# A transformer layer on eight cores: transposes by DMA, values computed in their own pair of heads, wider retrieval cells

### What does this kernel compute?

```python
# x: (4, 2048, 2048); M = 4 memories; 16 heads of 128
q, k, v = x @ w_q.T, x @ w_k.T, x @ w_v.T
sigma = elu(q) + 1
a_mem = einsum('bsd,mde->mbse', sigma, memories)
raw = einsum('bsd,md->mbs', sigma, memory_norms)
w = softmax(raw.mean(-1), axis=0)                       # over the memories
mem_out = einsum('mbse,mb->bse', a_mem / clip(raw, 1e-6)[..., None], w)
local = causal_attention(q, k, v)                       # softmax(q k^T / sqrt(128)) v, per head
x = layernorm(x + (g * mem_out + (1 - g) * local) @ w_o.T)    # g = sigmoid(gate)
# FFN: activations to 8 bits per row, weights to {-1, 0, 1} by mean(|w|)
h = relu(bitlinear(x, w_up)) ** 2                       # w_up: (4096, 2048)
x = layernorm(x + bitlinear(h, w_down))                 # w_down: (2048, 4096)
```

### What does the change do?

The transposes of the softmax weights, of the quantized x and of the quantized up values leave TensorE; SyncE issues them as DMA transposes from SBUF to SBUF, one per step, per block of x and per quarter of a block of up values. An output cell now follows five steps after its scores instead of three, with four softmax buffers instead of three and three buffers of turned weights instead of two. The values of a pair are made in the first eight steps of that pair, the keys of the next in its last eight; in the last eight steps of the last pair and behind them the first 13 retrieval cells are made. Cells go round four PSUM banks instead of two. A retrieval cell has 512 columns (two memories by 256), with an accumulator in SBUF, and five memory buffers of 16 KB a partition replace two of 32 KB. The first four q units are interleaved over eighths of x, and all units of the first 512 tokens come ahead of the next 512. Half of the sums of weight magnitudes go to ScalarE and all are done by step 16 of attention; 68 half pieces of ternary weights are made in the steps after, and 30 whole ones beside the retrieval; none are left for the up projection. Tiles move in SBUF to make room. The diff, cut to its core:

```diff
-QUNITS = ([(oc, 0) for oc in range(4)] + [(oc, 1) for oc in range(4)]
-          + [(oc, lc) for oc in range(4, NCK) for lc in (0, 1)]
+QUNITS = ([(oc, 0) for oc in range(NCK)] + [(oc, 1) for oc in range(NCK)]
           + [(oc, lc) for oc in range(NCK) for lc in (2, 3)])
 NQ = len(QUNITS)
+FIRST = 4
+QB = 6
+NSIG = 6
 NPAIR = 8
 NSTEP = 16 * NPAIR
-MAG_Q, MAG_KV = 32, 20
+LAG = 5
+NTAIL = NSTEP + LAG
+R0 = 16 * 7 + 8
...
+    cells = [("k", 0, n) for n in range(8)]
+    turned_in = 0
+    for step in range(NTAIL):
+        p, u = divmod(step, 16)
+        if p < NPAIR and u < 8:
+            cells += [("v", p, u), ("v", p, 8 + u)]
+        elif p < NPAIR - 1:
+            cells += [("k", p + 1, u - 8)]
+        else:
+            cells += [("r", turned_in // 8, turned_in % 8)]
+            turned_in += 1
+        if step == 16:
+            cells.append(("w", 0, 0))
+        if step == 18:
+            cells.append(("w", 1, 0))
+        if step % 2 and step >= LAG:
+            cells.append(("o", (step - LAG) // 2, 0))
...
+HALF_STEPS = [step for step in range(20, 112) if step % 8 < 6]
+NH = len(HALF_STEPS) // 2 * 2
+HALF_STEPS = HALF_STEPS[:NH]
+NA = 64 - NH // 2
...
-            query_weights(0)
-            chunk(0)
-            for oc in range(1, 4):
+            for oc in range(FIRST):
                 query_weights(oc)
+            chunk(0, 8)
+            query_weights(4)
             g.dma_start(mntb[:], mnB.ap()).then_inc(mn_in, 16)
-            chunk(1)
-            for oc in range(4, NCK):
+            for oc in range(5, NCK):
                 query_weights(oc)
-            chunk(2)
-            chunk(3)
-            for p in range(NPAIR):
-                if p:
-                    g.wait_ge(ac_mm, CELL["k", p - 1, 7] + 1)
-                else:
-                    g.wait_ge(q_mm, 32 + 4)
+            for lc in (1, 2, 3):
+                chunk(lc, 4)
...
+            def memory(i):
+                for half in range(2):
+                    c0, c1 = half * 4096, half * 4096 + 4096
+                    g.dma_start(membuf[i % 5][:, c0:c1], memB.ap()[i * 128:(i + 1) * 128, c0:c1]
+                                ).then_inc(mem_in[i % 5], 16)
...
+            def weights_turned(step):
+                i, half = divmod(step, 2)
+                j = step % 8
+                n = 128 * (j + 1)
+                sy.wait_ge(n_v, step + 1)
+                if i >= 3:
+                    sy.wait_ge(ac_mm, CELL["o", i - 3, 0] + 1)
+                dst = pt[i % 3][:, 0:(j + 1) * 512].rearrange("p (s c) -> p s c", c=256)
+                sy.dma_start_transpose(dst[:, :, half * 128:(half + 1) * 128], pp[step % 4][:, 0:2 * n]
+                                       ).then_inc(pt_in[step % 6], 16)
...
+            sy.wait_ge(wa_st[1], 16 * (NA // 2))
+            for b in range(8):
+                sy.wait_ge(xq_v, b + 1)
+                sy.dma_start_transpose(xqT[:, b * D:(b + 1) * D].rearrange("p (s c) -> p s c", c=128), xq[b % 2][:]
+                                       ).then_inc(xt_in[b % 2], 16)
+            for n in range(32):
+                ss, k = divmod(n, 4)
+                sy.wait_ge(rq_v, n + 1)
+                sy.dma_start_transpose(rqT[ss][:, k * 1024:(k + 1) * 1024].rearrange("p (s c) -> p s c", c=128),
...
+            for e in range(8):
+                t.wait_ge(x0_in[e], 16)
+                for n in range(FIRST):
+                    if e == 0:
+                        t.wait_ge(wq_in[n], 16)
+                    for dc in (2 * e, 2 * e + 1):
+                        mm = t.matmul(ps[n][:, 0:CH], wq[n][:, dc * 128:(dc + 1) * 128],
+                                      xTb[:, dc * CH:(dc + 1) * CH], start=(dc == 0), stop=(dc == NCK - 1))
+                    if e == 7:
+                        mm.then_inc(q_mm, 1)
...
+                if n >= QB:
+                    t.wait_ge(q_ev, n - QB + 1)
...
-                if i >= 2:
-                    t.wait_ge(ac_ev, i - 1)
-                return ps[4 + i % 2]
+                if i >= 4:
+                    was = CELLS[i - 4]
+                    if was[0] == "r":
+                        t.wait_ge(r_v, was[1] * 8 + was[2] + 1)
+                    else:
+                        t.wait_ge(ac_ev, ACT_CELL[was] + 1)
+                return ps[4 + i % 4]
...
+            def retrieved(i, ss):
+                t.wait_ge(mem_in[i % 5], 32 * (i // 5 + 1))
+                if i == 0 and ss == 0:
+                    t.wait_ge(sig_in, 256)
+                dst = free_cell(("r", i, ss))
+                for dc in range(NCK):
+                    mm = t.matmul(dst, sigT[dc][:, ss * 128:(ss + 1) * 128],
+                                  membuf[i % 5][:, dc * 512:(dc + 1) * 512],
+                                  start=(dc == 0), stop=(dc == NCK - 1))
+                mm.then_inc(ac_mm, 1)
...
-            def weights_turned(step):
-                n = 128 * (step % 8 + 1)
-                t.wait_ge(n_v, step + 1)
-                for b, s0, s1 in pieces_of[step]:
-                    if b >= 2:
-                        t.wait_ge(pt_ev, b - 1)
-                    for s_ in range(s0, s1):
-                        c0 = (s_ % 2) * n + (s_ // 2) * 128
-                        mm = t.transpose(psb[6 + b % 2][:, (s_ - s0) * 128:(s_ - s0 + 1) * 128],
-                                         pp[step % 3][:, c0:c0 + 128], idb[:])
-                    mm.then_inc(tb_mm, 1)
...
                 p = h // 2
-                step = 2 * i + 1
-                t.wait_ge(pt_ev, piece_end[step])
+                turned_in(t, 2 * i)
+                turned_in(t, 2 * i + 1)
...
-            for step in range(NSTEP + 2):
+            early = 0
+            for step in range(NTAIL):
                 p, u = divmod(step, 16)
                 if step < NSTEP:
                     scored(step)
-                if p < NPAIR - 1:
-                    if u < 8:
-                        keys(p + 1, u)
-                    else:
-                        values(p + 1, 2 * u - 16)
-                        values(p + 1, 2 * u - 15)
-                if 1 <= step <= NSTEP:
-                    weights_turned(step - 1)
-                if step % 2 and step >= 3:
-                    outputs((step - 3) // 2)
-            t.wait_ge(pt_ev, piece_end[-1])
-            t.wait_ge(swred_v, 1)
-            t.matmul(ps[6][0:1, 0:1], pm[:, 0:1], onecf[:, 0:1], start=True, stop=True)
-            t.matmul(ps[6][0:1, 1:2], pm[:, 1:2], onecf[:, 0:1], start=True, stop=True).then_inc(swsum_mm, 1)
-            t.wait_ge(sig_in, 256)
-            t.wait_ge(p_s, NSTEP)
+                if p < NPAIR and u < 8:
+                    values(p, u)
+                    values(p, 8 + u)
...
-                    if step >= 3:
-                        s.wait_ge(tb_mm, piece_end[step - 3])
-                    s.activation(pp[step % 3][:, 0:2 * n].rearrange("p (w c) -> p w c", w=2), scores(step), AF.Exp,
+                    if step >= 4:
+                        turned_in(s, step - 4)
+                    s.activation(pp[step % 4][:, 0:2 * n].rearrange("p (b w c) -> p w b c", w=2, c=128),
+                                 scores(step).rearrange("p w (b c) -> p w b c", c=128), AF.Exp,
                                  bias=nmax[:, step % 4:step % 4 + 1], accum_out=den[:, step % 4:step % 4 + 1]
...
+            def ternary_b(i):
+                thr = thrup if i < 64 else thrdn
+                v.wait_ge(wb_in[i % 2], 16 * (i // 2 + 1))
+                if i:
+                    v.wait_ge(tb_v, i)
...
+            def combined(n):
+                i, ss = divmod(n, 8)
+                bank = ps[4 + CELL["r", i, ss] % 4]
+                a = acc[:, ss * 256:(ss + 1) * 256]
+                if i % 2 == 0:
+                    v.wait_ge(r_s, (i // 2) * 8 + ss + 1)
+                    v.scalar_tensor_tensor(a, bank[:, 256:512], coefb[:, ss * M4 + 1:ss * M4 + 2], a,
+                                           ALU.mult, ALU.add).then_inc(r_v, 1)
+                else:
+                    v.wait_ge(ac_mm, CELL["r", i, ss] + 1)
+                    v.wait_ge(r_v, n - 7)
+                    vset(v.scalar_tensor_tensor(a, bank[:, 0:256], coefb[:, ss * M4 + 2:ss * M4 + 3], a,
+                                                ALU.mult, ALU.add))
+                    et = i // 2
+                    if et >= 2:
+                        v.wait_ge(t_mm, 2 * et - 2)
+                    v.scalar_tensor_tensor(mtok[et % 2][:, ss * 256:(ss + 1) * 256], bank[:, 256:512],
+                                           coefb[:, ss * M4 + 3:ss * M4 + 4], a, ALU.mult, ALU.add
+                                           ).then_inc(r_v, 1)
...
+            for step in range(NTAIL + 1):
                 c = step % 4
-                v.wait_ge(s_mm, step + 1)
-                v.tensor_reduce(nmax[:, c:c + 1], scores(step), AX.XY, ALU.max, negate=True).then_inc(mx_v, 1)
-                if step:
+                if step < NSTEP:
```

(145 more changed lines are left out.)

608 lines of the change are left out of this document (274 added, 334 removed).

### What does the profiler show before the change?

The page is one execution under the profiler, slowest core; times in us unless marked ns, Lnnn a source line. Parts: engine busy times, 40 slices in busy tenths (PEclk is TensorE's granted clock), DMA queues, the critical chain, the costliest instruction groups (busy, mean ns, idle before and its releaser), DMA issues.

```text
span 2103.2 us, 35804 instructions; the slowest of 8 cores (2081.0 to 2103.2 us)
## 1 busy us (share of the span) xinstructions
PE 1961.1 (93%) x13786; PEld 1268.7 (60%) x13786; DVE 1018.5 (48%) x1536; ACT 676.2 (32%) x1085; POOL 81.2 (4%) x154
## 2 busy tenths in 40 slices
PE   3999999999999999965999998999699999999998
PEld 1444465866767767744887877788444444444443
DVE  1335536656656533443354555454266877742222
ACT  1333323656655666654101100101033322321000
POOL 3000000000000000020000000001100000000000
PEclk9999999999999999987999999999899999999999
DMA  9928457544454211075298878988553656552200
GB/s 159 182 61 213 151 147 203 132 132 123 120 148 123 62 36 26 2 164 118 57 206 180 184 179 176 202 200 178 104 202 139 206 148 186 173 192 99 81 41 40
DMA packets 70866, 287.68 MB, mean 137 GB/s; under 512 B 8491, under 2 KB 18860, under 8 KB 53676
## 3 DMA queue, kind: packets, MB, share of 16 engines
q0 software_dynamic: 20576, 121.66, 28.4%
q1 hardware_dynamic: 50124, 163.73, 25.9%
HBM read 323.13 MB, written 37.75 MB: 172 GB/s over the span
## 4 chain that ended last, share of the span: by engine, by line
PE 73%; DMA 15%; DVE 5%; issue 3%; ACT 2%; POOL 0%; DVEq 0%; SPq 0%; ACTq 0%; POOLq 0%
PE ps_all L648 11%; PE ps_all L496 11%; PE ps_all L730 10%; PE ps_all L713 10%; PE ps_all L525 9%; PE ps_all L515 9%; DMA wstA<-wupB 7%; PE ps_all L582 3%; PE ps_all L567 3%; PE ps_all L597 3%; DMA swst<-wupB 2%; DMA yb<-x_own 1%; DMA wstA<-wdnB 1%; DMA wos<-woB 1%; DMA mntb<-mnB 1%
## 5 line engine op out<-in xcount | busy, mean ns | idle before, releaser
L648 PE MATMUL ps_all<-membuf,sigT 128*128 128x256 bf16 x4096 | 462.7, 277 | 30.8 <-DVE mtok L1007 30.8
L648 PEld LDWEIGHTS ps_all<-membuf,sigT 128*128 128x128 bf16 x4096 | 405.5, 99 | 84.8 <-issue 32.7
L942 DVE TENSOR_REDUCE nmax<-ps_all 128x1 f32<-128x256 f32 (+7 forms) x128 | 173.8, 1358 | 291.4 <-PE ps_all L570 291.4
L496 PE MATMUL ps_all<-xTb,wq 128*128 128x512 bf16 x1024 | 228.8, 382 | 32.2 <-DMA mntb<-mnB 32.2
L525 PE MATMUL ps_all<-vw,xTb 128*128 128x256 bf16 x2048 | 232.9, 273 | 0.0
L515 PE MATMUL ps_all<-xTb,kw 128*128 128x512 bf16 x1024 | 231.8, 380 | 0.0
L713 PE MATMUL ps_all<-wup,xqT 128*128 128x512 fp8e4 x1024 | 226.1, 379 | 0.0
L730 PE MATMUL ps_all<-wdn,rqT 128*128 128x512 fp8e4 x1024 | 221.7, 379 | 0.5 <-DMA wdn<-wdn 0.5
L525 PEld LDWEIGHTS ps_all<-vw,xTb 128*128 128x128 bf16 x2048 | 198.0, 98 | 22.1
L496 PEld LDWEIGHTS ps_all<-xTb,wq 128*128 128x128 bf16 x1024 | 98.0, 98 | 154.1 <-issue 42.2
L801 ACT ACTIVATE pp<-ps_all,nmax 128x256 bf16<-128x256 f32 (+7 forms) x128 | 156.2, 1220 | 107.0 <-DVE nmax L942 106.8
(11 more groups left out here) (137 smaller groups left out, 1618.8 us busy)
## 6 DMA issues: line engine op xcount, KB each, us to landing
swst<-wupB SPq DMA_DIRECT2D x64, 512.0 KB, 5.3
swst<-wdnB SPq DMA_DIRECT2D x64, 512.0 KB, 3.6
membuf<-memB POOLq DMA_DIRECT2D x32, 1024.0 KB, 28.4
wstA<-wupB SPq DMA_DIRECT2D x32, 1024.0 KB, 9.8
wstB<-wdnB SPq DMA_DIRECT2D x48, 512.0 KB, 4.2
wq<-wqB POOLq DMA_DIRECT2D x16, 512.0 KB, 49.9
xTb<-xB POOLq DMA_DIRECT2D x16, 512.0 KB, 56.1
kw<-wkB POOLq DMA_DIRECT2D x8, 1024.0 KB, 10.4
```

The source lines that it names most:

```text
L496: mm = t.matmul(ps[n % 4][:, 0:CH], wq[oc][:, dc * 128:(dc + 1) * 128], xTb[:, lc * 8192 + dc * CH: lc * 8192 + (dc + 1) * CH], start=(dc ...
L648: mm = t.matmul(ps[grp + m // 2][:, (m % 2) * 256:(m % 2) * 256 + 256], sigT[:, dc * OWN + ss * 128: dc * OWN + (ss + 1) * 128], membuf[bu ...
L942: v.tensor_reduce(nmax[:, c:c + 1], scores(step), AX.XY, ALU.max, negate=True).then_inc(mx_v, 1)
```

### What were the times without the change?

| | |
|---|---|
| device time, median of 3 runs | 2117.34 us (2114.43 to 2118.45) |
| the profiled execution: span of the slowest core | 2103.2 us (cores: 2081.0 to 2103.2) |
| TensorE matmul busy | 1961.1 us (93%) |
| VectorE busy | 1018.5 us (48%) |
| ScalarE busy | 676.2 us (32%) |
| GpSimd busy | 81.2 us (4%) |
| chain that ended last | PE 73%, DMA 15%, DVE 5%, issue 3%, ACT 2% |
| mean granted TensorE clock of that core | 0.978 |

### What happened to the run time?

The edit cost 2.8% of the run time.

The changed kernel takes 2173.97 us (median of 4 runs, 2161.82 to 2187.73), the kernel before 2117.34 us beside it: a ratio of 1.0277, interval 1.0246 to 1.0307, slower. In some executions the cores of one die or of both show a lower granted clock and the time is some per cent longer; the times and ratios here are those of the others. The profiled execution's slowest core spans 2170.3 us. The eight cores now lie between 2097.9 and 2170.3 us, where they lay between 2081.0 and 2103.2.

The account below looks back on a forecast made before the run. TensorE was taken as the bound, busy 1961 of 2103 us. Gains of 181 us less 16 us for stops left 165, hence about 1952 us; perhaps 17 us less idle gave 1935 us, range 1880 to 2010.

Parts of the forecast that it names:

- should keep up: SyncE's transposes, 64 to 512 KB a step: judged by a plain 512 KB load landing in 5.3 us, DMA engines 39% used.
- The way to the other side: Attention's turns at 7 us a step on one queue: 128 steps need 896 us, kernel about 2270 us; slower given 0.13.
- 85 us for the transposes that leave TensorE: Softmax transposes, 89.5 us, and those of x and up values, about 30: 85 of 120 us counted, as records overlap.
- 16 us for stops in the wide steps: Attention's wide steps: 16 us charged for stops, with VectorE's added half pieces and one cell of filler left.
- 40 us for the last pair, by fillers and a lag of five steps: Last pair of attention: 40 us of the 43.0 us wait for VectorE's scaled weights saved by filler cells and lag.
- 11 us from the earlier start: Kernel start: first units by eighths of x start TensorE about 11 us earlier than after the 32.2 us wait.
- 30 us for the transposes of x and of the up values: 384 transposes of x and squared up values leave TensorE: about 30 us by their share.
- the 17 us that the prediction took off last: Start of retrieval and output projection: idle time shrinks by perhaps 17 us, taking the forecast from 1952 to 1935 us.
- 20 of 30.8 us on the retrieval's stops: Retrieval's waits on mtok: four banks, five memory buffers and 30 instead of 40 ternary pieces save 20 of 30.8 us.
- No gain from the 512-column form: Retrieval matmuls: the 512-column form itself earns nothing, since 277 ns for 256 columns is pipelined and columns stay the same.
- 25 us of clock given back: TensorE's granted clock, 0.97 in attention and 0.96 in retrieval: fewer stops should give back some 25 us.

### Why was the prediction wrong?

Forecast was 1935 us (1880 to 2010), faster; measured was 2173.97 us, slower by 2.8%.

**The main cause** is the turning of the softmax weights by SyncE's DMA transposes, together with what was put around them. With those transposes back on TensorE, and all else of the change kept but the two PSUM banks that they need, the kernel took 2013.7 us instead of 2174.0: they cost 160 us, and the rest of the change is worth 97 us against the kernel before (2111.1 us beside that run). The cost comes of the two together: put alone into the kernel before, the same DMA transposes changed nothing in the total (2116.0 us, ratio 1.0006). These parts of the cost were seen:

- *What stood behind them in SyncE's queue.* The fetch of each half piece of ternary weights was issued behind a transpose, VectorE waited for it (146.8 us in all, up to 30.3 us at once), and the maximum of the next scores waited behind that. With those fetches moved to ScalarE's queue (and four store buffers for two) the kernel took 2093.2 us, 81 us less.
- *Starvation beside bulk loads.* While eight halves of memory pieces were loaded, one transpose needed 54 to 68 us to be issued, and the last pair of heads took 133 instead of 75 us. With three of the four memory pieces loaded there held back, that issue took 26 to 34 us and the pair 100 us; the whole kernel gained too little to be told from its scatter (2170.8 us). The same was seen on a small scale at each load of a pair's weights: with the fetches moved and those pieces held back, two steps' delay of the weight loads brought the issue of the widest step's transpose from 7.7 to 3.0 us and the fourth step of a head from 8.9 to 5.7 us. The 11 us that the kernel gained by it (2081.6 to 2070.1 us) are within the scatter.
- *The clock.* Where TensorE stopped often or long its granted clock was lower: 0.91 over attention and 0.66 in the worst 66 us, in which it was busy for 15; 0.954 over the whole executions, against 0.987 with the transposes on TensorE. A mean of 0.954 is 9% of the time at 1.2 instead of 2.4 GHz, one of 0.987 is under 3%. How much of the 160 us is this and how much the stops themselves was not separated.

With the fetches moved, the memory pieces held back and the weight loads delayed, the kernel still took 2070.1 us, 0.9837 of the kernel before, where the transposes on TensorE gave 0.9531. What makes up those remaining 3% was not separated either.

Step by step:

- *A plain 512 KB load lands in 5.3 us and the DMA engines are 39% used, so the DMA transposes "should keep up".* This step failed. The median transpose did land in 4.1 us. But the turned data, 50.36 MB more in the hardware queue, went in packets of 256 bytes in the trace's records (those under 512 B rose by 202,368) and took 43.1% of 2170.3 us less 25.9% of 2103.2 us, 391 us of all 16 engines: 129 GB/s, where the same queue before moved 163.73 MB in 545 us, 301 GB/s. By the records of the single packets, the softmax's moved at 119 GB/s, beside the loads of attention, and those of x and of the up values at 183 GB/s, in the two projections. The share of the DMA engines in attention went from 0.39 to 0.85, and with the softmax turned on TensorE it was 0.53. A median from rows of plain loads said nothing about the tail, and the tail was the cost. The Trainium skill, page "Advanced Engine Details and Errata", section "X-Bar Transpose (TRN2)", states that transpose DMAs are as fast as regular ones; this case's trace does not agree, with 129 GB/s, or 183 in the projections, against 301. The Trainium skill, page "DMA: Bandwidth & Descriptors", section "Latency and other measured facts", gives 261 GB/s for one kernel's transposes with a non-contiguous middle dimension; by the engines' time it was 129 here, amid other traffic.
- *The way to the other side* was named, but as too slow a turn on average (7 us a step), and given 0.13. The steps took 6.3 us on average (from the first scores at 321 to the last at 1124 us, means of the cores) against 5.1, and that mostly through a few long stops: against the kernel with the transposes on TensorE, five steps a core were more than 5 us longer each, 98 us together, of a net 113.
- *85 us for the transposes that leave TensorE*, some 55 of them the softmax's, was too much. Moved alone, in the kernel before, the softmax's transposes shortened seven pairs of heads by some 30 us in all; the rest of the change on top of that made it a loss. TensorE's busy time is 30 us less without them in the changed kernel.
- *16 us for stops in the wide steps* was too small with the transposes by DMA. Even with the fetches out of the way TensorE waited 57.7 us for the exponent that frees the score banks; it was 119.2 us in the changed kernel. With the transposes on TensorE that wait was not among its waits at all.
- *40 us for the last pair, by fillers and a lag of five steps.* The fillers held: with the transposes on TensorE the last 15 steps took 90 us with the work of 15 cells of about 3.5 us in them, where they had taken 75 us with none, so about 37 us were gained (75 + 52 less 90). With the DMA transposes five steps of lag, about 25 us, were no cover for an issue of 60 us.
- *11 us from the earlier start.* TensorE did start at 22 instead of 32 us, but the last q unit ended at 270 to 278 us against 268 to 270: the units then waited for x (7.3 us) and sigma. The gain was lost there.
- *30 us for the transposes of x and of the up values* held in the main: the output, up and down projections took 38 us less on core 0, with those transposes by DMA and no ternary fetches behind them. Some 14 of the 38 us are waits of TensorE that went, 9.2 us for the output weights and 4.7 for the quantized x, so 24 are the transposes'. The 9.2 us are what was seen of the 17 us that the prediction took off last, for idle time where the retrieval and the output projection start; no row gave that size. *20 of 30.8 us on the retrieval's stops* held as well: TensorE's wait there went to zero. *No gain from the 512-column form*: the retrieval's matmuls take 446.8 us instead of 462.7, most of them at a clock of 1.00 in place of 0.96, which accounts for the difference.
- *25 us of clock given back* had the wrong sign: the mean clock over the executions fell from 0.976 to 0.954, as the stops grew. With the transposes on TensorE it rose, to 0.987.

### What carries over to other kernels?

Before work moves to a DMA queue, list what else is in that queue and who waits for it: an in-order queue passes the tail of one user on to all others, and from there through an in-order engine to the bottleneck. Put transposes that are on a tight ring of buffers in a queue without weight fetches, and keep bulk loads away from them, or leave them on TensorE when its neighbours need the DMA; here 30 us of TensorE time bought 160 us. Judge a DMA by its longest landing beside the traffic of its stage and not by its median.

### What was not expected of the hardware?

- The same DMA transposes, in the kernel before, beside whose steps SyncE fetches only weights for the sums of magnitudes, shortened each pair of heads from 83 to 78 us, and cost 34 us in the one pair beside the memory loads: no net change (2116.0 us).
- An issue of a DMA transpose occupies SyncE's queue for 1.34 us as a median and for up to 65.5 us beside eight loads of 1 MB issued by GpSimd, during which the DMA engines' share stood at 1.13 of the window while they moved 136 GB/s.
- The cores of one execution lay 58 to 84 us apart with the fetches behind the transposes, 22 to 49 us with them in another queue, and 9 to 19 us with the transposes on TensorE. That the stops fall at random beside the other cores' traffic would explain it; this was not tried.
